# Adding the first sums and differences of a row-transformed convolution with accumulating DMAs

## The edit

At the pair of positions 0 and 1, sum and difference are formed with the factor -1/6 in them, where they were formed without it and each add applied it. DVE adds the sum to row 0 of the tiles, as before. Rows 1, 2 and 3 are added by six DMAs for each chunk, issued by GpSimd (POOL), that read `odd_b` or `sum_b` and accumulate into `value`, three rows by two halves. Each moves 128 partitions by 4 pieces of 96 float32, 384 bytes a piece, 192 KB in all. The copy of position 3's product to `odd_b`, and its sum into `sum_b`, wait until the chunk's six DMAs have landed. The pair of positions 2 and 3 is added as before.

```diff
-ROW_ADDS = {0: 0, 1: 8, 2: 0, 3: 8, 5: 2}
+ROW_ADDS = {0: 0, 1: 2, 2: 0, 3: 8, 5: 2}
+ACC_ROWS = (1, 2, 3)
...
+            def accumulate(c):
+                pool.wait_ge(s_sd, 8 * c + 4)
+                for j in ACC_ROWS:
+                    for m in range(HALVES):
+                        dst = value[:, m, c * CW:(c + 1) * CW].rearrange("p (t j w) -> p j t w", j=WT, w=W)[:, j]
+                        pool.dma_start(dst, (odd_b if j % 2 else sum_b)[:, m], accum_op=ALU.add).then_inc(s_acc, 16)
+
+            accumulate(0)
             for k in range(HALVES):
                 pool.wait_ge(s_taps, 16 * (k + 1))
...
+            for c in range(1, CCH):
+                accumulate(c)
...
                     if before in ITEM:
                         act.wait_ge(s_y, ADDED[ITEM[before]])
-                    act.activation(odd_b[:, m], product(r, m), ACT.Copy).then_inc(s_e, 1)
+                    if p == 3:
+                        act.wait_ge(s_acc, 16 * HALVES * len(ACC_ROWS) * (2 * i + h + 1))
+                    act.activation(odd_b[:, m], product(r, m), ACT.Copy, scale=-1.0 / 6.0 if p == 1 else 1.0
+                                   ).then_inc(s_e, 1)
...
-                    dve.tensor_tensor(sum_b[:, m], product(ITEM[i, h, p - 1], m), odd_b[:, m], ALU.add).then_inc(s_sd, 1)
+                    even = product(ITEM[i, h, p - 1], m)
+                    if p == 1:
+                        ins = dve.scalar_tensor_tensor(sum_b[:, m], even, -1.0 / 6.0, odd_b[:, m], ALU.mult, ALU.add)
+                    else:
+                        dve.wait_ge(s_acc, 16 * HALVES * len(ACC_ROWS) * (c + 1))
+                        ins = dve.tensor_tensor(sum_b[:, m], even, odd_b[:, m], ALU.add)
+                    ins.then_inc(s_sd, 1)
                 for m in range(HALVES):
                     dve.wait_ge(s_sd, base + m + 1)
-                    dve.tensor_tensor(odd_b[:, m], product(ITEM[i, h, p - 1], m), odd_b[:, m], ALU.subtract
-                                      ).then_inc(s_sd, 1)
+                    even = product(ITEM[i, h, p - 1], m)
+                    if p == 1:
+                        ins = dve.scalar_tensor_tensor(odd_b[:, m], even, -1.0 / 6.0, odd_b[:, m], ALU.mult, ALU.subtract)
+                    else:
+                        ins = dve.tensor_tensor(odd_b[:, m], even, odd_b[:, m], ALU.subtract)
+                    ins.then_inc(s_sd, 1)
...
-                factors = (-1.0 / 6.0,) * 4 if p == 1 else (1.0 / 24.0, 2.0 / 24.0, 4.0 / 24.0, 8.0 / 24.0)
+                factors = (1.0 / 24.0, 2.0 / 24.0, 4.0 / 24.0, 8.0 / 24.0)
                 for m in range(HALVES):
+                    if p == 1:
+                        dve.wait_ge(s_sd, base + m + 1)
+                        add(c, m, 0, sum_b[:, m], 1.0)
+                        continue
                     dve.wait_ge(s_sd, base + m + 3)
                     for j in (0, 2, 1, 3):
                         add(c, m, j, (odd_b if j % 2 else sum_b)[:, m], factors[j])
```

More of the change, by code:

```diff
@@ L365, in build @@
         s_rest = sem("rest_of_rows_ready")
+        s_acc = sem("first_sums_accumulated")
         s_agg, s_early = sem("first_chunks_aggregated"), sem("first_chunks_tuple")
```

## What the kernel has to compute

```python
def _gn(v, G=32, eps=1e-5): ...           # group norm, no affine part

def _L1_conv_ref(x, weight_matrix):       # 3x3, stride 1, padding 1
    w = weight_matrix.reshape(256, 3, 3, 256).transpose(3, 0, 1, 2)
    return jax.lax.conv_general_dilated(x, w, window_strides=(1, 1), padding=[(1, 1), (1, 1)], ...)

x = x + _L0_conv_ref(_gn(x), Wq, bq, Wk, bk, Wv, bv)   # x is 1 x 256 x 96 x 96, float32
x = x + _L1_conv_ref(_gn(x), L1_conv_weight_matrix)
```

## Baseline

| what | us |
|---|---|
| median of 3 runs | 457.21 (457.13 to 457.21) |
| the profiled execution, its own time | 457.04 |
| its span in the trace | 455.0 |
| PE busy | 422.1 (93%) |
| DVE busy | 401.7 (88%) |
| ACT busy | 225.4 (50%) |
| POOL busy | 128.3 (28%) |
| `value` adds of line 1431 from `sum_b`, 48 | 25.6 |
| `value` adds of line 1431 from `odd_b`, 48 | 25.0 |

### Its profile

One profiled execution on the slowest core, in us unless ns is written; L12 is line 12 of the kernel. 1 busy time (PEld: TensorE's weight loads), 2 busy tenths in 40 slices (PEclk: granted clock), 3 DMA queues, 4 the chain that ended last, 5 costly groups with the idle time before them and its releaser, 6 DMA issues.

```text
span 455.0 us, 6233 instructions
## 1 busy us (share of the span) xinstructions
PE 422.1 (93%) x2184; PEld 357.6 (79%) x2184; DVE 401.7 (88%) x661; ACT 225.4 (50%) x319; POOL 128.3 (28%) x162
## 2 busy tenths in 40 slices
PE   0399999998999999997899999999999999999996
PEld 0254444775787777775699999999999999999996
DVE  5889997982679999999999999999998998999785
ACT  1455776975789888886136235314313411522210
POOL 1126300003468998989810151000000000000000
PEclk9999999999999999999889999999999999999999
DMA  8970300124239888888301010000050000060016
GB/s 333 414 302 0 79 1 0 36 71 136 73 66 178 150 157 178 141 166 172 68 1 36 0 36 1 0 1 2 31 247 1 0 1 0 1 277 2 1 56 221
DMA packets 16544, 41.35 MB, mean 91 GB/s; under 512 B 2436, under 2 KB 11015, under 8 KB 15879
## 3 DMA queue, kind: packets, MB, share of 16 engines
q0 software_dynamic: 8400, 15.34, 18.0%
q1 hardware_dynamic: 8118, 25.68, 14.8%
HBM read 31.58 MB, written 9.44 MB: 90 GB/s over the span
## 4 chain that ended last, share of the span: by engine, by line
PE 57%; DVE 17%; ACT 14%; issue 5%; DMA 4%; POOL 1%; SPq 1%; DVEq 1%; ACTq 0%; POOLq 0%
PE psum L1058 34%; PE psum L885 9%; PE psum L1069 5%; DVE scratch L1267 4%; ACT scratch L689 3%; DMA xn<-x 3%; ACT scratch L683 2%; DVE value L1431 2%; PE psum L862 2%; ACT value L630 2%; ACT psum L680 2%; PE psum L850 2%; PE psum L870 2%; DVE stats L1301 2%; DMA table_ring<-inverse 1%
## 5 line engine op out<-in xcount | busy, mean ns | idle before, releaser
L1058 PE MATMUL psum<-v_ring,u_w 128*128 128x384 f32 x1008 | 183.4, 342 | 0.2
L1058 PEld LDWEIGHTS psum<-v_ring,u_w 128*128 128x128 f32 x1008 | 181.2, 188 | 1.0 <-DVE v_ring L1426 1.0
L785 ACT ACTIVATE v_ring<-v_buf 128x768 fp32r<-128x768 f32 x41 | 34.7, 846 | 105.4 <-PE psum L1058 48.9
L966 PE MATMUL psum<-wq_sb,scratch 128*128 128x256 f32 x288 | 72.7, 383 | 0.4 <-ACT scratch L689 0.4
L966 PEld LDWEIGHTS psum<-wq_sb,scratch 128*128 128x128 f32 x288 | 49.5, 190 | 12.6 <-ACT scratch L689 1.3
L885 PE MATMUL psum<-xn,scratch 128*128 128x512 f32 x104 | 47.6, 619 | 1.5 <-DVE scratch L1126 1.5
L1426 DVE TENSOR_TENSOR v_ring<-v_buf,v_ring 128x768 fp32r<-128x768 f32 x41 | 40.0, 975 | 2.9 <-ACT v_ring L785 2.8
L885 PEld LDWEIGHTS psum<-xn,scratch 128*128 128x128 f32 x104 | 20.4, 198 | 26.8 <-issue 24.8
L1185 DVE TENSOR_REDUCE ext<-scratch 128x1 f32<-128x1536 f32 x24 | 40.1, 1744 | 0.0
L1267 DVE TENSOR_TENSOR scratch<-scratch,psum 128x768 f32<-128x768 f32 x24 | 22.8, 950 | 17.6 <-ACT scratch L683 13.1
L483 POOL DMA_DIRECT2D table_ring<-inverse x24 | 20.3, 847 | 63.8 <-PE psum L955 63.5
(11 more groups left out here) (158 smaller groups left out, 671.1 us busy)
## 6 DMA issues: line engine op xcount, KB each, us to landing
xn<-x SPq DMA_DIRECT2D x12, 768.0 KB, 11.8
value<-x POOLq DMA_DIRECT2D x21, 384.0 KB, 5.5
table_ring<-inverse POOLq DMA_DIRECT2D x24, 288.0 KB, 5.4
out<-value SPq DMA_DIRECT2D x2, 3072.0 KB, 9.0
region_w<-wconv SPq DMA_DIRECT2D x6, 384.0 KB, 3.3
region_w<-forward SPq DMA_DIRECT2D x1, 1728.0 KB, 19.7
out<-value SPq DMA_DIRECT2D x1, 1536.0 KB, 5.2
scratch<-x SPq DMA_DIRECT2D x3, 384.0 KB, 4.6
```

The costliest lines, as they stand in the source:

```text
L785: act.activation(split_part(r, 0), transformed(r), ACT.Copy).then_inc(s_hi, 1)
L966: pe.matmul(query_ps[:, d], fq[:, j, a, d * P:(d + 1) * P], wq_sb[:, a, :], start=a == 0, stop=False)
L1058: last = pe.matmul(bank(r, m), u_w[:, n, p, wl, m * P:(m + 1) * P], v_ring[:, r % VS, vl, :, n // 3, n % 3:n % 3 + W], start=n == 0 and j ...
```

## A guess before measuring

PE was taken to bound the convolution. Waits of 8 us in four middle chunks, perhaps 3 us in the first and 2 us in the end, less some overlap, made 9 us: 466 us, range 457 to 492 us.

## Measured

Slower: a run takes 2.1% more time than it did.

The changed kernel takes 466.97 us (median of 4 runs, 466.66 to 467.24) against 457.17 us, 9.8 us more; the ratio is 1.0214 with a 95% interval of 1.0201 to 1.0226. It is slower, and within 1 us of the 466 us predicted. How that sum came about is another matter.

A forecast was written before the change was run, and what follows sets the result against it.

The forecast's parts named there:

- TensorE bounds the convolution, and VectorE's saved adds count for nothing: Convolution: PE busy all 40.00 us of both stretches; six DVE adds fewer, 3 us a chunk, counted as no gain.
- What is added is a wait for six DMAs: Position 3's copy and sum wait for six DMAs; 14.6 us are free in the last chunk.
- One issue takes 2.2 us for 512 pieces, six take 13 us, the last lands 19 us after the start: POOL's issues in each chunk: 2.2 us each, estimated from 1.26 us for 256 pieces; last landing some 6 us after issues.
- its rival: Issues stay at 1.26 us, all six DMAs land after 13 us, no wait shows: 456.5 us; within 0.2% given 0.20.
- So each of five chunks pays 2 to 3 us, and the end 2 us: Waits past PE's need: 2 us in each of four middle chunks, perhaps 3 us in the first, 2 us in the end.
- These terms add up to 13 us; 4 us were taken off as overlapping with VectorE's spare time: Summing the waits over the chunks: some overlap with DVE's new spare time, leaving 9 us in all.
- The size: Whole kernel: 9 us slower, 466 us; slower by over 0.2% given 0.70.

## Review

### Why the prediction came out right, and which of its steps failed

The changed kernel took 466.97 us against 457.17 us before, and 466 us was forecast. The main cause of the loss: in three of six chunks (2, 4 and 5, counted from 0) an output store ran beside the six accumulating DMAs and held them up, until the copy of position 3's product that waits for them, and behind it TensorE or the end of the kernel, was late. With the stores held back until the DMAs had landed, the kernel took 456.38 us in place of 466.97; with the two 3 MB stores alone held back, 458.45 us.

- **TensorE bounds the convolution, and VectorE's saved adds count for nothing.** Nearly right. With the adds of three rows left out and no DMAs at all, the kernel took 455.65 us, and TensorE's stretch in the convolution was 0.76 us shorter (194.32 against 195.08 us); some 16 us less of VectorE's work bought that much.
- **What is added is a wait for six DMAs; the last chunk leaves 14.6 us for it, a middle one some 17 us before TensorE needs the bank.** Right. A copy 14.6 us after the first issue cost nothing in chunk 2 with the stores held back; one 21.6 us after it stopped TensorE for 4.12 us, and in chunk 4 one 19.5 us after it for 1.66 us, so a middle chunk leaves 17.5 to 17.8 us. The forecast's price for a landing after 19 us, 2 us, was near what such a landing cost (1.9 us); what it had wrong is where and why DMAs land that late.
- **One issue takes 2.2 us for 512 pieces, six take 13 us, the last lands 19 us after the start.** This step failed. An issue that stands alone took POOL 1.27 us (chunk 5's first), as one with half the pieces did before the change (1.26 us): going from 256 to 512 pieces didn't lengthen it. Fewer do shorten it: with 128 larger pieces a DMA, chunk 0's six issues took 5.3 us. Chunk 0's six records begin at 247.71 us and end at 255.51 us, 7.8 us or 1.3 us for each; the page's mean of 2.4 us comes from records that overlap. Undisturbed, all six had landed after 11.7 to 11.8 us (chunks 0, 1 and 3, and chunk 4 with the stores held back), less even than the 13 us that the forecast gave its rival, in which no wait shows. The transfers (chunk 1's pieces run from 284.61 to 294.04 us, 9.4 us or 1.6 us a DMA) are a little slower than the issues and end last.
- **So each of five chunks pays 2 to 3 us, and the end 2 us.** Failed with it. Chunks 0, 1 and 3 pay nothing; chunk 2 pays 5.85 us, chunk 4 1.9 us and 0.4 us behind it, and the tail 2.5 us.
- **These terms add up to 13 us; 4 us were taken off as overlapping with VectorE's spare time.** Failed. No row stood behind this term, and it is at odds with counting nothing for VectorE. The spared work gave 0.76 us.
- **What was left out: the stores.** The forecast looked at the new DMAs by themselves. The kernel before already issues 3 MB stores at 328.40 and 401.20 us, inside the stretch in which the new DMAs of chunks 2 and 4 have to land, and a 1.5 MB store at 441.26 us (the first row below is both 3 MB stores):

```profile
328.40 73.19 SPq L448 DMA_DIRECT2D out<-value  x2
441.26 0.37 SPq L452 DMA_DIRECT2D out<-value  x1
```

- **The size.** 9 us forecast, 9.8 us measured. That is luck: an overestimate of the landing in every chunk, less a deduction without a source, came out about as large as the stores that weren't counted. The sum is no evidence for the steps.

How unevenly the two shared the engines is shown by the records of single pieces: between 332 and 334 us, with the store and the DMAs both under way, 64 pieces of each began, at 12,288 bytes a piece for the store and 384 for the DMAs. The Trainium skill, on the page "DMA: Bandwidth & Descriptors" (Queues, rings and completion order), says that each DMA engine takes turns between the queues that have work, a whole packet at a time. The trace agrees with the turns: piece for piece, the DMAs got 1/32 of the store's bytes (in chunk 4, from 408 to 414 us, their share was smaller, 109 pieces to 198). It does not explain all of the delay: beside the store the first piece of chunk 2's last three DMAs began at 331.18 us, with the store held back at 327.21 us, and in these 4 us none of their pieces moved. Why is open.

The same page of the Trainium skill (section "Why small descriptors are slow (HBM only)") says that transfers within SBUF don't suffer from small pieces as those with HBM do. For these accumulating transfers the runs show otherwise, and the measurement decides: the same bytes in pieces four times larger were transferred in 7.1 us in place of 9.4, and landed after 9.1 us in place of 11.7. That was the difference between a collision and none.

What stays open: POOL's pause of 3.5 to 3.75 us between two issues in chunks 2 and 5. It comes after 15 of the new DMAs and again after 16 more (8,192 pieces), and it is absent where all 36 DMAs together have 4,608 pieces. That fits a limit on the number of pieces, but these three counts don't show that there is one, nor what it is. By itself the pause cost nothing: it was there with the stores held back, and TensorE didn't stop. But in chunk 2 it put three DMAs behind the store, where chunk 4, without a pause, lost only 1.9 us; how much of chunk 2's 5.85 us is due to it was not tried apart.

### What to carry to other kernels

Before work goes from a busy engine to DMAs, list the transfers that already run in the stretch in which the new ones must land, large stores above all: a consumer that waits for small DMAs waits for the store beside them. When such a wait has slack alone and none with the store, move the store, which no engine waits for before the end, or make the DMAs shorter. A small rest is enough: in chunk 4 an eighth of the small DMAs' pieces was left when the store began, and the copy waited until the store's end. A sum that comes out right is checked chunk by chunk in the trace before its terms are believed.

### What the runs showed of the hardware

- 3,072 pieces of 384 bytes, accumulated from SBUF to SBUF, take 9.4 us of transfer (1.18 MB, 125 GB/s on average), and 11.7 us from first issue to the consumer's start; in 768 pieces of 1,536 bytes the same bytes take 7.1 us of transfer (166 GB/s) and 9.1 us in all.
- Beside a store of 12,288-byte pieces the DMA engines began 64 pieces of the store and 64 of the accumulating DMAs in 2 us (332 to 334 us), so the 384-byte DMAs advanced at 12 GB/s, where alone they ran at 125. In chunk 4 the last 365 pieces took 9 us beside the store.
- A stop of 4.12 us of TensorE cost about 1.6 us more: at 340 to 342 us the granted clock was 0.52 of full speed and at 342 to 344 us 0.63 (1.2 GHz for most of it), after 1.00 before the stop. Behind the stop of 1.66 us in chunk 4 the next 36 matmuls took 6.71 us, at a granted clock of 1.00 (416 to 424 us).

The stretches behind the longer stop (start and end, length, then busy time of PE, PEld, DVE, ACT and POOL, the granted clock, DMA share and GB/s):

```profile
340.00:342.00 2.00, 2.00 (x7) 2.00 (x8) 2.00 (x5) 1.68 (x3) 0.00 (x0) 0.52 0.00 0
342.00:344.00 2.00, 2.00 (x9) 2.00 (x8) 2.00 (x4) 0.00 (x0) 0.00 (x0) 0.63 0.00 0
344.00:346.00 2.00, 2.00 (x13) 2.00 (x12) 2.00 (x6) 0.00 (x0) 0.00 (x0) 1.00 0.00 0
```
